# Scale and bias of a turned layer norm on ScalarE in place of VectorE, and the gelu table loaded earlier, in a two-layer gated block on eight cores

## The chip, the cores and the metric

The kernel runs on the 8 cores of one Trainium2 chip. Each core holds its own 2 of the 16 sequences and runs the same program; the cores don't talk to each other. The time is device microseconds of the slowest core, for one execution. TensorE (PE in the rows) multiplies matrices, VectorE (DVE), ScalarE (ACT) and GpSimd (POOL) work element by element, and SyncE (SP) starts the transfers. Each engine takes its own list of instructions in order and waits on semaphores for the others.

## The reference

The input has 16 sequences of 128 tokens with 128 features. Two cross-attention stages and a mixture of eight experts come first (about a third of the time). The last stage is a stack of six layers, each a local attention and a gated feed-forward; the change lies in the feed-forward:

```python
def shift_tokens(t):
    a, s = jnp.split(t, 2, -1)
    s = jnp.pad(s, ((0, 0), (1, 0), (0, 0)))[:, :-1]
    return jnp.concatenate([a, s], -1)

def ffn_layer(x, g, bln, W1, b1, W2, b2):
    mu = x.mean(-1, keepdims=True)
    var = ((x - mu) ** 2).mean(-1, keepdims=True)
    xn = (x - mu) / jnp.sqrt(var + 1e-05) * g + bln
    hg = xn @ W1 + b1
    a, gate = jnp.split(hg, 2, -1)
    return a * jax.nn.gelu(gate, approximate=False) @ W2 + b2

for i in range(DEPTH):
    x = attn_layer(shift_tokens(x), Wqkv[i], q_scale[i], k_scale[i], Wo[i]) + x
    x = ffn_layer(shift_tokens(x), ln_g[i], ln_b[i], W1[i], b1[i], W2[i], b2[i]) + x
```

Everything is float32 and 128x128 per sequence. The attention has 16 heads of 64 features and a window of 32 tokens.

## The kernel before

The work of the last stage is cut into 12 units: unit n is sequence n mod 2 in layer n div 2 (`UNITS = B * DEPTH` = 12). Each engine has its own loop over h that interleaves neighbouring units in an order written out by hand: in one turn of the loop an engine finishes unit n (softmax, attention output, norm, feed-forward) while the queries and keys of unit n+1 are being made. Nothing is planned by a program; the order of the calls in each engine's block is the order of the instructions.

The part around the change is this chain. `attended` (DVE) adds the attention output to the residual; `shifted` (PE) shifts the tokens; `moments_out` (DVE) takes mean and variance; `root_of_variance` (POOL) takes the root; `normed` (DVE) subtracts the mean and multiplies by the root, into `xn`. `normed_turned` (PE) transposes `xn` into a bank of PSUM, and `normed_out` takes it from there to SBUF as `xnT`, multiplying by g and adding b, which after the transpose are one number per partition (the columns L_G and L_B of `LC`). `gate_up` (PE, line 947) multiplies `xnT` by the gate's half of W1; `gelus` (ACT) applies gelu; `linear_up` (PE, line 953) makes the other half; `gated` (DVE) multiplies the two.

The same engines meanwhile carry the next unit's attention. `queries_normed` (DVE, line 1601) scales its queries and `keys_normed` (DVE, line 1609) its keys, after POOL has added their two rotated parts (`turned`, line 639, semaphore `kaddB`). `scores` (PE, line 961 for the band that masks, line 967 for queries by keys) waits for `kn`, which `keys_normed` sets, and its results go through `maxima` (DVE, line 1637) to `exps` (ACT, line 1275). The order around it is, on DVE, with `last` unit n and `late` unit n+1:

```python
                if 1 <= last < UNITS:
                    normed(last)
                    normed_out(last)
                if 2 <= late < UNITS:
                    keys_normed(late)
```

and on PE `normed_turned`, `gate_up`, `scores`, `linear_up`. For n = 0 the same three DVE calls stand ahead of the loop. So `normed_out` of unit n stands ahead of `keys_normed` of unit n+1 eleven times (n = 0 to 10), and once, for n = 11, with nothing behind it.

On ScalarE each function needs its table in place. A load is inserted by the compiler ahead of the first activation that isn't in the table present; `gelu_table` and `exp_table` are one-column activations on zeros whose use is that the load comes with them. `v1` and `v0` are the two halves of the values, which `values_out` copies out of PSUM; `v1` lies in the bank that `next_residual` writes later.

Of the kernel before, what the change touches and what calls it, by code (L numbers as in the profile page):

```python
# [24 lines left out]
ALU = mybir.AluOpType  # L25
ACT = mybir.ActivationFunctionType
# [4 lines left out]
B = B_ALL // CORES  # L31
# [42 lines left out]
UNITS = B * DEPTH  # L74
L_G, L_B, L_BA, L_BG, L_QK = 0, 1, 2, 2 + FC, 2 + 2 * FC
# [101 lines left out]
def flamingo(nc, a, out):  # L177

    with ExitStack() as ctx:
        def sb(name, shape, dt=F32):  # L180
            return ctx.enter_context(nc.sbuf_tensor(name, shape, dt))

        def sem(name):
            return ctx.enter_context(nc.semaphore(name))
# [36 lines left out]
        LC = sb("LC", [128, DEPTH, L_ALL])  # L221
# [121 lines left out]
        def blocks(p):  # L343
# [22 lines left out]
        xnT = sb("xnT", [D, T])  # L366
# [5 lines left out]
        done = {name: sem(name) for name in (  # L372
            "xsT", "kA", "kB", "qA", "qB", "ksqA", "ksqB", "qsqA", "qsqB", "kmA", "kmB", "qmA", "qmB", "kaddA", "kaddB", "qaddA", "qaddB", "ss",
# [6 lines left out]
        bank = {"xT": pC[:, 1, 0:T], "qA": pC[:, 0, :], "qB": pC[:, 1, :], "kA": pC[:, 0, :], "kB": pC[:, 1, :], "ss": pC[:, 1, 0:T], "ss_step": pC[:, 1, T:2 * T], "v0": pC[:, 0, :],  # L380
                "v1": pC[:, 1, :], "qr": pAB[:, :, 0:T], "kr": pAB[:, :, T:2 * T], "O0": pD[:, 0, :], "O1": pD[:, 1, :], "y": pD[:, 0, 0:D], "sh": pD[:, 0, D:2 * D],
                "xnT": pD[:, 0, 2 * D:3 * D], "hg": pD[:, 1, :], "ha": pD[:, 0, :], "z": pD[:, 0, 3 * D:4 * D]}
# [7 lines left out]
        def eight(j):  # L390

            return slice(8 * E * j, 8 * E * j + 8 * E)

        def chunks(x):
            return x.rearrange("p (c t) -> p c t", t=T)
# [90 lines left out]
        def unit(n):  # L486

            return n % B, n // B, (n // B) % 2
# [253 lines left out]
        def _(pe):  # L742
# [333 lines left out]
            def next_residual(n):  # L1076

                pe.wait_ge(done["xab"], n + 1)
                if n + B < UNITS:
                    pe.wait_ge(done["vo1"], n + B)  # L1080
                    pe.matmul(bank["xT"][0:64], xab[:, 0:64], ident[:], start=True, stop=False, skip_group_check=True)
                    ins = pe.matmul(bank["xT"][64:128], xab[:, 64:128], shift[:], start=True, stop=False, skip_group_check=True)
                    ins.then_inc(done["zx"], 1)
# [117 lines left out]
            for h in range(3, UNITS + 3):  # L1201
                mid, old, late = h - 1, h - 2, h - 3
# [36 lines left out]
        def _(act):  # L1239
            def values_out(n, j):  # L1240

                act.wait_ge(done[f"v{j}"], n + 1)
                act.copy(v[:, n % 2, eight(j)], bank[f"v{j}"]).then_inc(done[f"vo{j}"], 1)  # L1243

            def gelu_table(n):

                act.activation(warm[:, 1:2], zeros[:, 0:1], ACT.Gelu)

            def gelus(n):

                l = unit(n)[1]
                act.wait_ge(done["hg"], n + 1)
                for c in range(FC):
                    act.activation(gate[:, c, :], bank["hg"][:, 128 * c:128 * c + 128], ACT.Gelu, bias=LC[:, l, L_BG + c:L_BG + c + 1]).then_inc(done["gelu"], 1)

            def exp_table(n):

                act.activation(warm[:, 0:1], zeros[:, 0:1], ACT.Exp)

            def x_out_turned(n):  # L1260

                act.wait_ge(done["zT"], n + 1)
                act.copy(xsT[:], bank["xT"]).then_inc(done["xsT"], 1)  # L1263

            def squared(n, x, half):

                name = "qk"[x], "AB"[half]
                act.wait_ge(done[name[0] + name[1]], n + 1)
                act.activation(sq[:, 2 * x + half, :], rows(n, name[0] + name[1]), ACT.Square).then_inc(done[name[0] + "sq" + name[1]], 1)  # L1269

            def exps(n, g):

                act.wait_ge(done[f"neg{g}"], n + 1)
                for h in range(4 * g, 4 * g + 4):
                    ins = act.activation(prob[:, h, :], group(g)[:, 128 * (h % 4):128 * (h % 4) + 128], ACT.Exp, bias=nm[:, h:h + 1],  # L1275
                                         accum_out=psums[:, h:h + 1])
                ins.then_inc(done[f"e{g}"], 1)
# [7 lines left out]
            def attended_out(n, j):  # L1285

                act.wait_ge(done[f"O{j}"], n + 1)
                act.copy(oT[:, 4 * j:4 * j + 4, :], chunks(bank[f"O{j}"])).then_inc(done[f"oT{j}"], 1)
# [238 lines left out]
            for h in range(3, UNITS + 3):  # L1527
                mid, old, late = h - 1, h - 2, h - 3
                if late < UNITS:
                    exps(late, 2)  # L1530
                if old < UNITS:
                    x_out_turned(old)
                if late < UNITS:
                    exps(late, 1)
                    exps(late, 0)
                if old < UNITS:
                    squared(old, 0, 1)
                    squared(old, 0, 0)
                if late < UNITS:
                    exps(late, 3)  # L1540
                if old < UNITS:
                    squared(old, 1, 0)
                    squared(old, 1, 1)
                if late < UNITS:
                    probs_turned_out(late, 0)
                    probs_turned_out(late, 2)
                    probs_turned_out(late, 1)
                    probs_turned_out(late, 3)
                    attended_out(late, 0)
                    attended_out(late, 1)  # L1550
                if old < UNITS:
                    values_out(old, 1)
                if late < UNITS:
                    gelus(late)
                if old < UNITS:
                    gelu_table(old)
                if mid < UNITS:
                    exp_table(mid)
                if old < UNITS:
                    values_out(old, 0)  # L1560

        @block.vector
        def _(dve):
# [48 lines left out]
            def normed(n):  # L1612

                dve.wait_ge(done["root"], n + 1)
                dve.tensor_scalar(xn[:], bank["sh"], mv[:, 0:1], mv[:, 3:4], ALU.subtract, ALU.mult).then_inc(done["xn"], 1)

            def normed_out(n):

                l = unit(n)[1]
                dve.wait_ge(done["xnT"], n + 1)  # L1620
                dve.tensor_scalar(xnT[:], bank["xnT"], LC[:, l, L_G:L_G + 1], LC[:, l, L_B:L_B + 1], ALU.mult, ALU.add).then_inc(done["xnTo"], 1)  # L1621

            def gated(n):

# [537 lines left out]
            moments_out(0)  # L2162
            queries_normed(1)
            normed(0)
            normed_out(0)
            keys_normed(1)

            for h in range(3, UNITS + 4):
                old, late, last = h - 2, h - 3, h - 4
                if 1 <= last < UNITS:  # L2170
                    normed(last)
                    normed_out(last)
                if 2 <= late < UNITS:
                    keys_normed(late)
                if 1 <= late < UNITS:
                    maxima(late, 2)
                if 0 <= last < UNITS:
                    gated(last)
                if 1 <= late < UNITS:
                    maxima(late, 1)  # L2180
                    sums_inverted(late, 2)
                    maxima(late, 0)
                    maxima(late, 3)
                    sums_inverted(late, 1)
                if 0 <= last < UNITS:
                    x_out(last)
                if 1 <= late < UNITS:
                    sums_inverted(late, 0)
                if 2 <= old < UNITS:
                    multiplied(old, 0, 1)  # L2190
                    multiplied(old, 0, 0)
                if 1 <= late < UNITS:
                    sums_inverted(late, 3)
                if 2 <= old < UNITS:
                    multiplied(old, 1, 1)
                    multiplied(old, 1, 0)
                    norms_inverted(old)
                if 1 <= late < UNITS:
                    attended(late)
                    moments_out(late)  # L2200
                if 2 <= old < UNITS:
                    queries_normed(old)
# [120 lines left out]
```

## Time and profile before

| what | value |
|---|---|
| median of 3 runs | 448.94 us (448.54 to 449.51) |
| the profiled execution's own time | 447.79 us |
| its span, first to last instruction, slowest core | 446.0 us (the cores: 442.3 to 446.0) |
| busy share of the span: PE, DVE, ACT, POOL | 80%, 64%, 57%, 40% |
| granted TensorE clock, mean of the slowest core | 0.977 |
| time of one unit in the steady part of the last stage | 22.90 us |

The time is that of the whole launch, the span what lies between the first and the last instruction on the slowest core; they differ by 1.8 us. A busy share is a mean over stages with different limits, so what a change is worth is read from the stretch in which it lies. All rows here are of core 3, the slowest.

### The profile page before, as it was taken

What the parts mean: (1) busy time and instruction counts of PE and PEld (TensorE: products, weight loads), DVE (VectorE), ACT (ScalarE), POOL (GpSimd) and SP (SyncE); (2) the same over time, 40 slices, a digit from 0 to 9 for tenths busy, and PEclk for the clock granted to TensorE, in tenths of its full rate; (3) what the DMA queues carried; (4) which work ended last, traced back from release to release, by engine and by line L of the source; (5) the groups of instructions that cost most, each with busy time, mean ns of one, the idle gap of its engine ahead of it and who ended that gap; (6) DMA issues with size and microseconds to landing.
All of it is one profiled execution on the core that took longest, in us unless ns stands there. A gap on an engine that the chain in (4) does not pass through costs nothing.

```text
span 446.0 us, 9898 instructions; the slowest of 8 cores (442.3 to 446.0 us)
## 1 busy us (share of the span) xinstructions
PE 357.9 (80%) x3902; PEld 287.1 (64%) x3902; DVE 283.4 (64%) x751; ACT 256.3 (57%) x806; POOL 176.9 (40%) x187
## 2 busy tenths in 40 slices
PE   0041896779888688999999999999999898989887
PEld 0020756569677457786777767686868586868686
DVE  0777759464454864758585757676767575757562
ACT  4942111146673426585858576766767585849472
POOL 0009201224044163676372727282726253534400
PEclk9999999599999996999999999999999999999999
DMA  4998000000001600000060007000700060000000
GB/s 102 270 336 331 3 0 1 1 0 1 1 2 32 211 2 1 1 3 1 32 212 1 1 2 243 1 1 1 243 1 2 2 242 2 1 1 1 1 7 8
DMA packets 4323, 25.78 MB, mean 58 GB/s; under 512 B 971, under 2 KB 2228, under 8 KB 3252
## 3 DMA queue, kind: packets, MB, share of 16 engines
q1 hardware_dynamic: 4276, 25.14, 17.0%
q8 instruction: 31, 0.51, 0.4%
q14 instruction: 16, 0.13, 0.1%
HBM read 25.01 MB, written 0.13 MB: 56 GB/s over the span
## 4 chain that ended last, share of the span: by engine, by line
PE 39%; ACT 18%; DVE 12%; issue 2%; POOLq 0%; POOL 0%; ACTq 0%
ACT arena L1275 13%; PE pAB L967 6%; PE pD L1056 6%; PE pD L1065 5%; PE pC L1012 5%; ACT arena L1269 3%; DVE arena L1609 3%; PE pC L1021 3%; PE pAB L961 3%; DVE nm L1637 2%; PE pAB L1044 2%; PE pAB L1033 2%; PE pAB L885 1%; DVE xnT L1621 1%; PE pD L1073 1%
## 5 line engine op out<-in xcount | busy, mean ns | idle before, releaser
L645 POOL TENSOR_TENSOR arena<-arena,rsum 128x512 f32<-128x512 f32 x44 | 45.7, 1040 | 103.7 <-DVE rsum L1651 103.7
L1275 ACT ACTIVATE arena<-pAB,nm 128x128 f32<-128x128 f32 x192 | 68.4, 394 | 20.6 <-DVE nm L1637 20.6
L639 POOL TENSOR_TENSOR arena<-arena 128x512 f32<-128x512 f32 x48 | 60.0, 1269 | 19.6 <-DVE arena L1571 19.6
L1637 DVE TENSOR_REDUCE nm<-pAB 128x4 f32<-128x512 f32 x48 | 31.6, 680 | 39.4 <-PE pAB L967 39.4
L1275 ACT ACTIVATION_READ_ACCUMULATOR arena<-pAB,nm 128x1 f32 x192 | 44.9, 234 | 0.0
L1243 ACT COPY arena<-pC 128x512 f32<-128x512 f32 x24 | 13.9, 578 | 52.1 <-PE pC L1012 52.1
L1571 DVE TENSOR_TENSOR arena<-pC,tables 128x1024 f32<-128x1024 f32 x26 | 30.6, 1220 | 4.8 <-ACT arena L1269 4.8
L747 PE MATMUL pAB<-ident_sb,XD 128*128 128x128 f32 x2 | 0.9, 446 | 37.9 <-DVE XD L174 37.9
L1571 DVE TENSOR_TENSOR arena<-pD,tables 128x1024 f32<-128x1024 f32 x22 | 25.9, 1220 | 5.0 <-ACT arena L1269 5.0
L1044 PE MATMUL pAB<-ident_sb,arena 128*128 128x128 f32 x192 | 27.6, 276 | 0.2
L1283 ACT COPY arena<-pAB 128x512 f32<-128x512 f32 x46 | 26.0, 676 | 3.0 <-PE pAB L1044 2.1
L1006 PE MATMUL pC<-xsT,WL 128*128 128x128 f32 x208 | 26.2, 280 | 1.5 <-ACT xsT L1263 1.5
L967 PEld LDWEIGHTS pAB<-arena 32*128 32x128 f32 x768 | 23.8, 196 | 5.1 <-issue 5.1
L1006 PEld LDWEIGHTS pC<-xsT,WL 128*128 128x128 f32 x208 | 24.9, 196 | 2.3 <-ACT xsT L1263 1.2
L967 PE MATMUL pAB<-arena 32*128 32x128 f32 x768 | 26.2, 287 | 0.0
L747 PEld LDWEIGHTS pAB<-ident_sb,XD 128*128 128x128 f32 x2 | 0.4, 180 | 38.7 <-issue 38.7
L1056 PE MATMUL pD<-arena 128*64 128x128 f32 x384 | 24.7, 277 | 0.5
L1012 PE MATMUL pC<-WL,xsT 128*128 128x512 f32 x48 | 24.8, 637 | 0.2 <-DVE rnT L1593 0.2
L1065 PE MATMUL pD<-WL,arena 128*128 128x128 f32 x192 | 24.6, 281 | 0.0
L1420 ACT ACTIVATE arena<-pD,CO 128x128 f32<-128x128 f32 x64 | 18.1, 367 | 10.8 <-PE pD L877 8.1
L1065 PEld LDWEIGHTS pD<-WL,arena 128*128 128x128 f32 x192 | 22.3, 191 | 2.1 <-issue 1.9
L1056 PEld LDWEIGHTS pD<-arena 128*64 128x64 f32 x384 | 21.1, 136 | 3.9 <-issue 2.7
(333 smaller groups left out, 885.9 us busy)
## 6 DMA issues: line engine op xcount, KB each, us to landing
WL<-w_l SPq DMA_DIRECT2D x6, 2624.0 KB, 11.3
arena<-mw SPq DMA_DIRECT2D x1, 2048.0 KB, 15.9
WL<-mw SPq DMA_DIRECT2D x1, 2048.0 KB, 21.5
W<-w SPq DMA_DIRECT2D x1, 972.0 KB
R<-r SPq DMA_DIRECT2D x1, 840.0 KB, 7.9
W<-w SPq DMA_DIRECT2D x1, 568.0 KB, 9.2
rope_sb<-rope SPq DMA_DIRECT2D x1, 384.0 KB
B<-l_b SPq DMA_DIRECT2D x1, 384.0 KB
```

The source lines that it names most:

```text
L639: pool.tensor_tensor(r[:, 4 * x + 1 + half, :], r[:, 4 * x + 1 + half, :], r[:, 4 * x + 3 * (1 - half), :], ALU.add).then_inc(done[f"{name ...
L645: pool.tensor_tensor(prob[:, in_group(g), :], prob[:, in_group(g), :], rsum[:, in_group(g)].unsqueeze(2).to_broadcast([T, 4, T]), ALU.mult ...
L967: ins = pe.matmul(group(g)[:, 128 * c:128 * c + 128], r[at, 1 + half, c, :], r[at, 5 + half, c, :], start=False, stop=(c == 3 and half == ...
L1006: ins = pe.matmul(rows(n, name)[:, 128 * c:128 * c + 128], weight(n, W_QKV + x * INNER + 512 * half + 128 * c, 128), xsT[:], start=True, s ...
L1012: pe.matmul(bank[f"v{j}"], xsT[:], weight(n, W_QKV + 2 * INNER + 512 * j, 512), start=True, stop=True).then_inc(done[f"v{j}"], 1)
L1044: ins = pe.transpose(group(g)[:, 128 * i:128 * i + 128], prob[:, 4 * g + i, :], ident[:])
L1056: ins = pe.matmul(bank[f"O{j}"][o:o + E, at:at + T], v[:, n % 2, E * h:E * h + E], probT[:, h, :], start=True, stop=True)
L1065: ins = pe.matmul(bank["y"], oT[:, c, :], weight(n, W_O + D * c, D), start=(c == 0), stop=(c == 7))
L1275: ins = act.activation(prob[:, h, :], group(g)[:, 128 * (h % 4):128 * (h % 4) + 128], ACT.Exp, bias=nm[:, h:h + 1], accum_out=psums[:, h:h ...
L1283: act.copy(probT[:, in_group(g), :], chunks(group(g))).then_inc(done[f"p{g}"], 1)
L1571: dve.tensor_tensor(out_, src, tab, ALU.mult).then_inc(done[f"{name}m{b}"], 1)
L1637: dve.tensor_reduce(nm[:, in_group(g)], chunks(group(g)), AX.X, ALU.max, negate=True).then_inc(done[f"neg{g}"], 1)
```

## The change

`normed_out` moves from DVE to ACT as an `Identity` activation whose scale and bias are the same two columns. It stands behind `values_out` of the first values half and ahead of `gelus`. The small `gelu_table` call, which stood behind `gelus`, now stands ahead of `values_out`. PE's wait for `vo1` in `next_residual` is dropped: ACT now sets `xnTo` after that copy, and `gate_up` waits for it.

```diff
                 pe.wait_ge(done["xab"], n + 1)
                 if n + B < UNITS:
-                    pe.wait_ge(done["vo1"], n + B)
                     pe.matmul(bank["xT"][0:64], xab[:, 0:64], ident[:], start=True, stop=False, skip_group_check=True)
...
+            def normed_out(n):
+
+                l = unit(n)[1]
+                act.wait_ge(done["xnT"], n + 1)
+                act.activation(xnT[:], bank["xnT"], ACT.Identity, bias=LC[:, l, L_B:L_B + 1], scale=LC[:, l, L_G:L_G + 1]).then_inc(done["xnTo"], 1)
+
...
                     attended_out(late, 0)
                     attended_out(late, 1)
+                    gelu_table(late)
                 if old < UNITS:
                     values_out(old, 1)
                 if late < UNITS:
+                    normed_out(late)
                     gelus(late)
-                if old < UNITS:
-                    gelu_table(old)
...
-            def normed_out(n):
-
-                l = unit(n)[1]
-                dve.wait_ge(done["xnT"], n + 1)
-                dve.tensor_scalar(xnT[:], bank["xnT"], LC[:, l, L_G:L_G + 1], LC[:, l, L_B:L_B + 1], ALU.mult, ALU.add).then_inc(done["xnTo"], 1)
...
             normed(0)
-            normed_out(0)
             keys_normed(1)
...
                     normed(last)
-                    normed_out(last)
                 if 2 <= late < UNITS:
```

On VectorE, in one turn of the loop, from the queries of unit n+1 (line 1601; 1606 after the change) to the first maxima. `waits` are the semaphores of an instruction; `arena` holds the queries and keys. Before:

```order
L1601 SCALAR_TENSOR_TENSOR arena<-pAB,arena 128x512 [waits qaddA,kr]
L1601 SCALAR_TENSOR_TENSOR arena<-pAB,arena 128x512
L1615 TENSOR_SCALAR xn<-pD,mv 128x128 [waits root]
L1621 TENSOR_SCALAR xnT<-pD,LC 128x128 [waits xnT]
L1609 SCALAR_TENSOR_TENSOR arena<-pAB,arena 128x512 [waits kaddB]
L1609 SCALAR_TENSOR_TENSOR arena<-pAB,arena 128x512
L1637 TENSOR_REDUCE nm<-pAB 128x4 [waits S]
```

After:

```order
L1606 SCALAR_TENSOR_TENSOR arena<-pAB,arena 128x512 [waits qaddA,kr]
L1606 SCALAR_TENSOR_TENSOR arena<-pAB,arena 128x512
L1620 TENSOR_SCALAR xn<-pD,mv 128x128 [waits root]
L1614 SCALAR_TENSOR_TENSOR arena<-pAB,arena 128x512 [waits kaddB]
L1614 SCALAR_TENSOR_TENSOR arena<-pAB,arena 128x512
L1636 TENSOR_REDUCE nm<-pAB 128x4 [waits S]
```

The instruction that waits for the transpose is gone, and the keys follow `xn` with only POOL's `kaddB` to wait for.

On ScalarE, in one turn, from the attention outputs (line 1288; 1293 after) to the gelus and the table behind them. Before:

```order
L1288 COPY arena<-pD 128x512 [waits O0]
L1288 COPY arena<-pD 128x512 [waits O1]
L1243 COPY arena<-pC 128x512 [waits v1]
L1254 ACT_TABLE_LOAD
L1254 ACTIVATE gate<-pD,LC 128x128 [waits hg]
L1254 ACTIVATE gate<-pD,LC 128x128 x2
L1247 ACTIVATE warm<-zeros 128x1
L1258 ACT_TABLE_LOAD
```

After, up to the gelus (there line 1259):

```order
L1293 COPY arena<-pD 128x512 [waits O0]
L1293 COPY arena<-pD 128x512 [waits O1]
L1252 ACT_TABLE_LOAD
L1252 ACTIVATE warm<-zeros 128x1
L1242 COPY arena<-pC 128x512 [waits v1]
L1248 ACTIVATE xnT<-pD,LC 128x128 [waits xnT]
L1259 ACTIVATE gate<-pD,LC 128x128 [waits hg]
```

The load of the gelu table stands ahead of the values copy instead of behind it, the number of loads in a turn is as before (one for gelu, one for exp), and `xnT` has no load between it and the gelus.

## Rows read from the trace of the kernel before

**Rows 1.** The page's head: the span of the slowest core.

```profile
span 446.0 us, 9898 instructions; the slowest of 8 cores (442.3 to 446.0 us)
```

**Rows 2.** Busy time by stretch: ten consecutive units, first and last.

```profile
core 3: us, PE busy (x) PEld busy (x) DVE busy (x) ACT busy (x) POOL busy (x), PEclk, DMA share, GB/s
189.55:212.45 22.90, 21.17 (x255) 16.75 (x255) 15.48 (x36) 15.93 (x53) 16.71 (x19) 1.00 0.01 2
...
395.65:418.55 22.90, 21.17 (x255) 16.75 (x255) 15.48 (x36) 15.93 (x53) 10.08 (x10) 1.00 0.00 1
```

**Rows 3.** The chain that ended last: start us, us, engine, tile, line.

```profile
281.24 1.21 DVE arena L1609 x2
282.58 1.02 PE pAB L961 x4
...
304.14 1.21 DVE arena L1609 x2
```

**Rows 4.** Timeline of one unit: start us, us, engine, line; [idle before <-releaser].

```profile
272.27 0.66 PE L1044 MATMUL pAB<-ident_sb,arena 128*128 128x128 f32 x4
272.97 2.08 PE L1056 MATMUL pD<-arena 128*64 128x128 f32 x32
275.09 0.58 ACT L1288 COPY arena<-pD 128x512 f32<-128x512 f32 x1 [0.40 <-PE pD L1056]
279.43 1.27 POOL L639 TENSOR_TENSOR arena<-arena 128x512 f32<-128x512 f32 x1
279.82 0.58 ACT L1243 COPY arena<-pC 128x512 f32<-128x512 f32 x1 [4.15 <-PE pC L1012]
280.42 1.28 ACT L1254 ACT_TABLE_LOAD   x1
280.48 0.31 PE L1090 MATMUL pD<-ident_sb,xn 128*128 128x128 f32 x1
280.83 0.41 DVE L1621 TENSOR_SCALAR xnT<-pD,LC 128x128 f32<-128x128 f32 x1 [0.42 <-PE pD L1090]
281.15 1.28 DVE L1609 SCALAR_TENSOR_TENSOR arena<-pAB,arena 128x512 f32<-128x512 f32 x2
281.29 0.94 PE L947 MATMUL pD<-xnT,WL 128*128 128x128 f32 x6 [0.51 <-DVE xnT L1621]
282.26 0.88 ACT L1254 ACTIVATE gate<-pD,LC 128x128 f32<-128x128 f32 x3 [0.56 <-PE pD L947]
282.58 1.02 PE L961 MATMUL pAB<-band_sb,identb_sb 128*128 128x512 bf16 x4 [0.35 <-DVE arena L1609]
283.53 2.07 PE L967 MATMUL pAB<-arena 32*128 32x128 f32 x64
286.39 0.37 ACT L1275 ACTIVATE arena<-pAB,nm 128x128 f32<-128x128 f32 x1 [1.18 <-DVE nm L1637]
```

**Rows 5.** Waits over the whole run: us in total, times, longest.

```profile
PE pAB L961 <- DVE arena L1609: 3.9, 11, 0.4
```

**Rows 6.** ACT's 128x128 activations by line: min/median/max ns, first and last start.

```profile
L1299 ACT ACTIVATE tables<-pAB x2: 258/268/277, 30.1 to 50.7; 128x128 f32<-128x128 f32 x2
L1254 ACT ACTIVATE gate<-pD,LC x36: 358/367/369, 190.7 to 441.6; 128x128 f32<-128x128 f32 x36
L1436 ACT ACTIVATE arena<-pAB,CO x2: 367/367/367, 118.7 to 145.6; 128x128 f32<-128x128 f32 x2
L1348 ACT ACTIVATE arena<-tables,CO x8: 491/498/506, 13.3 to 15.4; 128x128 f32<-128x128 f32 x8
```

**Rows 7.** Timeline, expert stage: a hand-over from ACT to PE.

```profile
94.30 0.27 ACT L1403 COPY arena<-pAB 128x128 f32<-128x128 f32 x1 [1.37 <-PE pAB L855]
...
94.62 1.16 PE L877 MATMUL pD<-arena 128*128 128x128 f32 x8 [0.35 <-ACT arena L1403]
```

**Rows 8.** Timeline of the tail, unit 11.

```profile
438.23 0.55 POOL L655 TENSOR_TENSOR mv<-mv,minus_half 128x1 f32<-128x1 f32 x1 [1.02 <-DVE mv L1680]
438.81 0.41 DVE L1615 TENSOR_SCALAR xn<-pD,mv 128x128 f32<-128x128 f32 x1 [0.66 <-POOL mv L655]
...
439.65 0.41 DVE L1621 TENSOR_SCALAR xnT<-pD,LC 128x128 f32<-128x128 f32 x1 [0.42 <-PE pD L1090]
440.11 0.94 PE L947 MATMUL pD<-xnT,WL 128*128 128x128 f32 x6
```

## The prediction, made before the changed kernel ran

> **What bounds the kernel now.** I read the views from the coarse to the fine. The head of the page gives the span, 446.0 us [rows 1]. The busy time by stretch shows that the last stage is a machine with one period: ten units in a row take 22.90 us each, with PE busy 21.17 us, DVE 15.48 and ACT 15.93, at a granted clock of 1.00 [rows 2]. No engine is full: PE has 1.73 us of gaps in each unit, so the period is set by a loop of hand-overs, and only what lies on that loop counts. The chain that ended last names it: DVE's keys (line 1609) at 281.24, then PE's band and scores (lines 961, 967), and again line 1609 at 304.14, one period of 22.90 later [rows 3]. In between the chain runs through maxima, exps, the attention's products and the residual; I take those as they are, since the change touches none of them. The list of waits prices the one link of interest: PE's line 961 waited for DVE's keys 11 times, 3.9 us together, 0.35 each [rows 5]. The timeline of one unit shows why the keys are late [rows 4]. `xn` is transposed by 280.48 + 0.31 = 280.79; DVE stands idle 0.42 us for that, then does `normed_out` at 280.83 for 0.41, and only then the keys, 281.15 to 282.43. POOL's half of the keys was ready at 279.43 + 1.27 = 280.70. PE meanwhile does `gate_up` from 281.29 to 282.23 and idles until 282.58.
>
> **The change, part by part.** One unit, in the clock of [rows 4].
>
> *The keys on DVE.* Without `normed_out` ahead, the keys wait only for POOL's 280.70. The hand-over from POOL to DVE took 438.81 - (438.23 + 0.55) = 0.03 us [rows 8]; from DVE's keys to PE it took 282.58 - 282.43 = 0.15, the most that I allow for POOL's too. So the keys start at 280.73 to 280.85, end 1.28 later at 282.01 to 282.13, and PE may start line 961 0.15 after that: 282.16 to 282.28.
>
> *The new activation on ACT.* It is of a kind that no row shows: PSUM source, 128x128, with both scale and bias from a column. An activation with neither took 268 ns (line 1299), one with a bias column 367 (lines 1254, 1436) [rows 6]. If the second column comes free, it takes 0.37; if it costs what the first one did, 367 + 99 = 0.47 (an estimate from these rows); the slowest activation of this size with a column, from SBUF with strided output, took 0.50 (line 1348), and with another 0.10 that is 0.60, my upper end. I take 0.47, since the two nearest kinds differ by just such a column. It starts when DVE's did, 280.83: ACT also starts 0.03 after PE's end (gelu at 282.26 after line 947's 282.23). The hand-over from ACT to PE took 94.62 - 94.57 = 0.05 [rows 7], as DVE's does here (281.24 to 281.29). So `gate_up` starts at 281.35 and ends at 282.29, against 282.23 now; with 0.37 it ends at 282.19, with 0.60 at 282.42.
> The Trainium skill, page "ScalarE: Activation LUTs", section "What ACT_TABLE_LOAD costs", puts an activation at 186 ns + 0.833 ns per element with immediate operands, and 93 ns more for each column operand. By it this one would take an estimated 479 ns and the sum below would be 0.1 us smaller in all. For one column it says 387 where the trace has 367. The same page's "Rules for kernel authors" sends multiply and add to VectorE, which speaks against the change; as to the instruction alone the rows agree with it (0.41 on DVE, 0.47 on ACT).
>
> *PE.* Line 961 now stands behind two things, `gate_up` and the keys. Where nothing is missing, PE's pieces overlap by 0.07 (line 961 ends 283.60, 967 starts 283.53); a piece with several semaphores, as line 961 has, started 0.04 after the one ahead of it at worst here (line 1044 ends 272.93, 1056 starts 272.97). So behind `gate_up` it starts at 282.22 to 282.33, and with the keys' 282.16 to 282.28 I take 282.26. That is 0.32 us ahead of 282.58. The ends: activation of 0.37 and no bubble, 282.16, a gain of 0.42; activation of 0.60 and a bubble, 282.46, a gain of 0.12.
>
> *Does the gain stay?* Everything behind line 961 moves with it: scores, maxima, `linear_up`, exps, and by them the next unit. What could hold it back is what doesn't pass through line 961. On ACT that is gelus, exp table and the second values copy; ACT idled 1.18 us for the maxima before exps [rows 4], so it has room for the 0.32, and for the 0.06 by which gelus start later, before the small call taken from behind them is counted. `gated` uses the gelus only after `linear_up`, over 3 us later. The weights' transfers start from a semaphore of the feed-forward and shift along.
>
> *The table.* Now the load of gelu's table lies at 280.42 to 281.70, under the wait for `hg`. In the new place it runs from about 275.67 to 276.95, after the attention output's copy (275.09 + 0.58) and in a gap of 4.15 us that ends at 279.82. Cost nothing, cover 2.9 us. Without the move the load would sit at 280.42 ahead of the new activation and delay `gate_up` by 0.87 us. The values copy ends at 280.40, 0.43 ahead of when the activation may start.
>
> *The dropped wait on PE* had long been met (the copy ended 280.40, the piece runs about 6 us later): nothing either way, at most a few hundredths.
>
> *The tail.* For unit 11 no keys follow. `gate_up` at 440.11 starts 0.05 later because of the longer activation [rows 8]; -0.04 to +0.19 by the ends.
>
> **The sum.** 11 x 0.32 = 3.5 us, less 0.05: 3.5 us. The profiled execution took 447.79, 1.15 under the median of the runs and 1.8 over its span; so 444.3 for it (span 442.5), and for a median like the one shown 448.94 - 3.5 = 445.4.
>
> **The rivals.**
> *A, the forecast*: 0.22 to 0.42 a unit, 2.4 to 4.6 us, 444.3 to 446.5. For it: the 0.35 us wait stands in every unit with the same size, and POOL is ready early. Chance 0.78.
> *B, the activation is long* (0.60 or so): 0.12 to 0.23 a unit, 446.4 to 447.6. For it: nobody has timed this kind here. Against: the two kinds from PSUM are far shorter. Chance 0.08.
> *C, given back or never there*: the gap before line 961 is PE's own (its two waits and a weight load in bf16), or another path turns up with little slack. If the gap stays 0.35 after `gate_up`, each unit is 0.06 longer, 11 x 0.06 = 0.7, 449.6; if half of the gain is lost to another path, 447.2. Against the first: the chain and the waits both give the keys, and pieces with as many semaphores start within 0.04 of their forerunner. Chance 0.06 for the first, which is no change within 0.2%, and 0.04 for the second.
> *D, slower*: `Identity` isn't served from gelu's table on the chip and a load of 1.28 us comes between the transpose and `gate_up`. It decides from about 0.38 us on; 1.28 would put line 961 at 282.26 + 1.28 = 283.54, 0.96 later than now, 11 times, 459.5. Against: the compiled order of the changed kernel has no load there, and in the kernel before the bias-adding line 1436 ran in 367 ns between gelus. Chance 0.04 with whatever else of this size lies on ACT's side.
>
> **How the numbers follow.** The time is A's, 445.4. The range takes A and most of B: 444.3 to 446.8 leaves out the upper part of B, C and D, somewhat under 2 in 10. 0.2% of the time is 0.9 us, about what a measurement of this kernel can tell from no change. A, B and half-lost C are over it: 0.90. C's first form is same, 0.06; D slower, 0.04.
>
> **What would show it.** In the profile after: ten units of about 22.58 us instead of 22.90; DVE's keys starting with POOL's end (0.05 to 0.15 behind it) and no longer behind the transpose; ACT's new activation at 0.47; PE's gap before line 961 gone or under 0.1, its releaser no longer DVE's keys; the gelu table's load in the idle stretch ahead of the values copy; ACT's idle before exps still over 0.7. I am wrong if the gap before line 961 is still 0.3, or if the time lost there comes back as a wait before line 1275, 1021 or 1056.

## The result: 443.94 us against 448.48, a little more than was forecast

The changed kernel took 443.94 us (median of 6 runs, 442.90 to 445.47), the kernel before 448.48 in the 6 runs beside it (three of them those shown at first, with a median of 448.94). The ratio is 0.9903, with a 95% interval of 0.9875 to 0.9930. The forecast was 445.4 with a range of 444.3 to 446.8: the direction and the way the gain comes about held, one bound in the forecast was set too late and so the gain too small, and the time lies 0.4 us under the range.

Ratios here and below leave out the executions in which one die or both ran at a lower granted clock and longer: one of x7 (482.25 us), one of x8 (454.91), and two of the kernel before that were run beside x5 to x8 (464.40 and 464.63).

The head of the page and the busy time by stretch after, which answer to [rows 1] and [rows 2] (us, then each engine's busy time, PEclk, DMA):

```profile
span 442.5 us, 9889 instructions; the slowest of 8 cores (438.2 to 442.5 us)
```

```profile
191.57:214.01 22.44, 21.00 (x257) 16.74 (x256) 15.07 (x34) 16.52 (x53) 16.25 (x18) 1.00 0.01 2
214.01:236.52 22.51, 21.07 (x257) 16.76 (x255) 15.16 (x34) 16.52 (x53) 11.86 (x12) 1.00 0.35 121
...
393.98:416.46 22.48, 21.04 (x257) 16.75 (x256) 15.16 (x34) 16.52 (x53) 10.07 (x10) 1.00 0.01 1
```

A unit takes 22.5 us where it took 22.90 [rows 2]. DVE lost 0.3 us of busy time a unit and ACT gained 0.6, which matters to neither: the shorter period comes out of PE's idle time, which fell from 22.90 - 21.17 = 1.73 us to 22.51 - 21.07 = 1.44. The other 0.1 is PE's busy time, 21.17 before: as the timeline below shows, line 961 now starts 0.12 ahead of the end that the profile gives for `gate_up` (280.70 + 0.94), and that stretch is counted once.

The timeline of one unit after, the same place as [rows 4] (all times 0.64 us smaller up to the transpose):

```profile
274.45 0.59 ACT L1293 COPY arena<-pD 128x512 f32<-128x512 f32 x1 [0.39 <-PE pD L1056]
275.05 1.28 ACT L1252 ACT_TABLE_LOAD   x1
276.34 0.20 ACT L1252 ACTIVATE warm<-zeros 128x1 f32<-128x1 f32 x1
278.79 1.27 POOL L639 TENSOR_TENSOR arena<-arena 128x512 f32<-128x512 f32 x1
279.18 0.59 ACT L1242 COPY arena<-pC 128x512 f32<-128x512 f32 x1 [2.64 <-PE pC L1012]
279.84 0.31 PE L1089 MATMUL pD<-ident_sb,xn 128*128 128x128 f32 x1
280.09 1.29 DVE L1614 SCALAR_TENSOR_TENSOR arena<-pAB,arena 128x512 f32<-128x512 f32 x2 [0.32 <-POOL arena L639]
280.19 0.46 ACT L1248 ACTIVATE xnT<-pD,LC 128x128 f32<-128x128 f32 x1 [0.42 <-PE pD L1089]
280.70 0.94 PE L947 MATMUL pD<-xnT,WL 128*128 128x128 f32 x6 [0.55 <-ACT xnT L1248]
281.52 1.02 PE L961 MATMUL pAB<-band_sb,identb_sb 128*128 128x512 bf16 x4
281.67 0.89 ACT L1259 ACTIVATE gate<-pD,LC 128x128 f32<-128x128 f32 x3 [1.02 <-PE pD L947]
282.48 2.07 PE L967 MATMUL pAB<-arena 32*128 32x128 f32 x64
285.33 0.37 ACT L1280 ACTIVATE arena<-pAB,nm 128x128 f32<-128x128 f32 x1 [0.79 <-DVE nm L1636]
```

The reader is to see three things. DVE's keys (now line 1614) start at 280.09, 0.03 behind POOL's end, while the transpose is still running. ACT's activation (line 1248) and the keys run side by side where `normed_out` and the keys ran one after the other. And line 961 (`scores`) has lost its "[0.35 <-DVE arena L1609]": it starts 1.68 us after the transpose's start, where it took 282.58 - 280.48 = 2.10 [rows 4]. That is the whole 0.42 us.

The chain after, which answers to [rows 3], names other pieces at this place:

```profile
278.09 1.91 PE pC L1012 x4
280.70 0.94 PE pD L947 x6
281.64 0.91 PE pAB L961 x4
282.55 2.04 PE pAB L967 x64
```

The keys have left it; it goes through `gate_up`. Yet in this unit the keys hold line 961 a little longer than `gate_up` does, as x6 shows below; the chain names only one of two bounds that lie 0.05 us apart.

### The profile page after: what moved, and what is told of

The parts are those of the page before. It is cut to its first block, busy times and chain, and to the rows that moved or that the text cites. A ratio compares the mean times of both kernels' runs of the same rounds, so it can differ in the third digit from the quotient of the medians.

```text
span 442.5 us, 9889 instructions; the slowest of 8 cores (438.2 to 442.5 us)
## 1 busy us (share of the span) xinstructions
PE 358.8 (81%) x3902; PEld 289.2 (65%) x3902; DVE 279.2 (63%) x739; ACT 263.7 (60%) x819; POOL 176.9 (40%) x187
## 4 chain that ended last, share of the span: by engine, by line
PE 52%; ACT 26%; DVE 15%; issue 3%; POOL 2%; DMA 1%; SPq 0%; POOLq 0%; DVEq 0%; ACTq 0%
ACT arena L1280 13%; PE pD L1056 6%; PE pAB L967 6%; PE pD L1065 5%; PE pC L1012 5%; ACT arena L1274 3%; PE pD L877 3%; PE pC L1021 3%; PE pAB L885 3%; PE pD L947 3%; PE pAB L961 2%; DVE nm L1636 2%; PE pAB L1044 2%; PE pAB L1033 2%; PE pC L801 2%
## 5 line engine op out<-in xcount | busy, mean ns | idle before, releaser
L1006 PE MATMUL pC<-xsT,WL 128*128 128x128 f32 x208 | 27.1, 286 | 1.5 <-ACT xsT L1268 1.5
L1006 PEld LDWEIGHTS pC<-xsT,WL 128*128 128x128 f32 x208 | 25.9, 202 | 2.3 <-ACT xsT L1268 1.2
L967 PEld LDWEIGHTS pAB<-arena 32*128 32x128 f32 x768 | 22.5, 186 | 5.1 <-issue 5.1
L967 PE MATMUL pAB<-arena 32*128 32x128 f32 x768 | 24.8, 276 | 0.0
```

Of the source, the lines that this page charges most:

```text
L967: ins = pe.matmul(group(g)[:, 128 * c:128 * c + 128], r[at, 1 + half, c, :], r[at, 5 + half, c, :], start=False, stop=(c == 3 and half == ...
L1006: ins = pe.matmul(rows(n, name)[:, 128 * c:128 * c + 128], weight(n, W_QKV + x * INNER + 512 * half + 128 * c, 128), xsT[:], start=True, s ...
```

## The experiments

Each unit's length is read from the starts of line 961, first and last, ten units apart. For before it is (419.98 - 190.98) / 10 = 22.90, for the changed kernel (416.46 - 191.57) / 10 = 22.49. In the times of whole runs 0.4 us a unit is 1%, and the intervals there are 0.17% to 0.34% to either side; in the traces the two kernels that change nothing (x1, x3) repeat their unit within 0.02 us.

Three theories stood at first. **Theory 1**: everything comes from DVE, where `normed_out` no longer holds up the keys. **Theory 2**: the table load and the small call have left ACT's path between gelus and exps. **Theory 3** gave the dropped wait on PE a part of it, the 0.08 us a unit by which the gain was larger than forecast.

**x1, the table's move alone, on the kernel before.**

```diff
                     attended_out(late, 1)
+                    gelu_table(late)
                 if old < UNITS:
                     values_out(old, 1)
...
-                if old < UNITS:
-                    gelu_table(old)
```

> The kernel before with one part of the change: the small gelu call moves ahead of the first values copy, normed_out stays on VectorE. Theory 1 (the whole gain comes from taking normed_out out of the queue ahead of the keys on VectorE): the load was hidden before and is hidden now, so a unit stays 22.90 us and the time within 0.2% of before. Theory 2 (the gain comes from the table load and the small call leaving ScalarE's path between gelus and exps): a unit drops towards 22.50 us and the time by about 4.4 us.

Measured: ratio 0.9993 (0.9976 to 1.0010). First and last start of line 961:

```profile
190.71 1.02 PE L961 MATMUL pAB<-band_sb,identb_sb 128*128 128x512 bf16 x4 [0.35 <-DVE arena L1608]
...
419.71 1.02 PE L961 MATMUL pAB<-band_sb,identb_sb 128*128 128x512 bf16 x4 [0.35 <-DVE arena L1608]
```

229.00 / 10 = 22.90 us a unit, and the wait for the keys stands as it was. Theory 2 falls.

**x2, the changed kernel with the small gelu call where it was.**

```diff
                     attended_out(late, 1)
-                    gelu_table(late)
...
                     gelus(late)
+                if old < UNITS:
+                    gelu_table(old)
```

> The changed kernel with the small gelu call back behind the gelus. The compiled order puts the load behind the new activation and ahead of the gelus, not ahead of the activation as the prediction had it. Theory 1: load from 280.65 to 281.93 in the clock of the changed kernel, gelus 0.28 us later than now, ScalarE's idle before exps shrinks from 0.79 to about 0.4 us, a unit stays 22.50 us, ratio to before 0.990. Theory 2 (the table's move carries the gain): a unit goes back to about 22.90 us. The prediction's own sentence (load ahead of the activation, 0.87 us) would give 23.3 us or more.

Measured: ratio 0.9902 (0.9870 to 0.9934), and (415.44 - 190.49) / 10 = 22.50 us a unit. ACT in one unit (its trace is of another core, so the clock is another):

```profile
279.13 0.46 ACT L1248 ACTIVATE xnT<-pD,LC 128x128 f32<-128x128 f32 x1 [0.42 <-PE pD L1089]
279.61 1.28 ACT L1259 ACT_TABLE_LOAD   x1
...
280.90 0.88 ACT L1259 ACTIVATE gate<-pD,LC 128x128 f32<-128x128 f32 x3
281.67 0.21 ACT L1252 ACTIVATE warm<-zeros 128x1 f32<-128x1 f32 x1
281.88 1.28 ACT L1263 ACT_TABLE_LOAD   x1
...
284.29 0.37 ACT L1280 ACTIVATE arena<-pAB,nm 128x128 f32<-128x128 f32 x1 [0.43 <-DVE nm L1637]
```

The load now starts behind the new activation: there is none ahead of it, so `Identity` runs with the exp table still in place. It covers itself with `gate_up`; gelus are 0.3 us late, and ACT still idles 0.43 us before exps instead of 0.79. The table's half of the change is worth nothing in either direction, and only widens ACT's reserve.

**x3, the dropped wait put back.**

```diff
                 if n + B < UNITS:
+                    pe.wait_ge(done["vo1"], n + B)
```

> The changed kernel with TensorE's wait for vo1 in next_residual put back. Theory 1: long met, nothing, a unit stays 22.50 us within 0.02. Theory 3 (the surplus over the forecast, 0.08 us a unit, comes from the dropped wait): a unit 22.58 us.

Measured: ratio 0.9910 (0.9878 to 0.9942), and (416.28 - 191.22) / 10 = 22.51 us a unit: nothing beyond the 0.02 of scatter, where Theory 3 wanted 22.58. Theory 3 falls.

**x4, the same two calls in the other order, both on VectorE.**

```diff
                     normed(last)
-                    normed_out(last)
                 if 2 <= late < UNITS:
                     keys_normed(late)
+                if 1 <= last < UNITS:
+                    normed_out(last)
...
```

The same swap is made for n = 0, ahead of the loop.

> The kernel before with only the order of two calls on VectorE changed: keys_normed first, normed_out behind it, both on VectorE. Theory 1 (it takes the second engine): the keys end early but normed_out starts only behind them, at 281.3 where it now starts at 280.2 in the clock of the changed kernel; gate_up runs from 281.76, line 961 at 282.58 instead of 281.52, so a unit is about 23.5 us, the time about 7 us over before (ratio 1.015). Rival (the order alone would do, since the keys are what the scores wait for): a unit 22.50 us, ratio 0.990.

Measured: ratio 1.0118 (1.0088 to 1.0148), and (426.17 - 191.60) / 10 = 23.46 us a unit. The first of the ten takes 23.08, the nine behind it (426.17 - 214.68) / 9 = 23.50 each, which is the expected 0.60 over before. Why the first is shorter was not looked into. Over the whole run it is 1.2%, 5 to 6 us (the expected 7 us was too much).

```profile
282.53 0.31 PE L1090 MATMUL pD<-ident_sb,xn 128*128 128x128 f32 x1
282.78 1.29 DVE L1609 SCALAR_TENSOR_TENSOR arena<-pAB,arena 128x512 f32<-128x512 f32 x2 [0.32 <-POOL arena L639]
283.99 0.40 DVE L1621 TENSOR_SCALAR xnT<-pD,LC 128x128 f32<-128x128 f32 x1
284.44 0.94 PE L947 MATMUL pD<-xnT,WL 128*128 128x128 f32 x6 [1.60 <-DVE xnT L1621]
285.21 1.03 PE L961 MATMUL pAB<-band_sb,identb_sb 128*128 128x512 bf16 x4
```

The keys start as early as in the changed kernel, but now `normed_out` is behind them and PE idles 1.60 us for it. So it isn't the order alone that pays: the two have to run on two engines. Theory 1 stands.

What was open after these four was the size. The forecast had line 961 held by `gate_up` at 282.22 or later, in the clock of [rows 4]; it came at 282.16. Three theories: held by `gate_up` alone (G), by the keys alone with `gate_up` far behind (K), or a tie of the two (T).

**x5, the keys made ready earlier.**

```diff
-                if 2 <= old < UNITS:
-                    attended_kept(old)
-                    root_of_variance(old)
                 if 3 <= mid < UNITS:
                     turned(mid, 1, 1)
+                if 2 <= old < UNITS:
+                    attended_kept(old)
+                    root_of_variance(old)
```

> The changed kernel with GpSimd's last sum for the keys moved ahead of its two small calls (kept residual, root), so that VectorE's keys start right behind xn, about 0.4 us earlier than now. Theory G (behind the change TensorE's line 961 is held by gate_up alone, 0.12 us ahead of its end): a unit stays 22.50 us. Theory K (it is held by the keys, 0.14 us behind their end): a unit drops, by up to 0.4 us. Theory T (a tie of both within 0.02): stays 22.50.

Measured: ratio 0.9888 (0.9863 to 0.9913), and (413.99 - 189.33) / 10 = 22.47 us a unit.

```profile
277.40 1.28 DVE L1614 SCALAR_TENSOR_TENSOR arena<-pAB,arena 128x512 f32<-128x512 f32 x2
277.56 0.31 PE L1089 MATMUL pD<-ident_sb,xn 128*128 128x128 f32 x1
277.91 0.46 ACT L1248 ACTIVATE xnT<-pD,LC 128x128 f32<-128x128 f32 x1 [0.42 <-PE pD L1089]
278.42 0.94 PE L947 MATMUL pD<-xnT,WL 128*128 128x128 f32 x6 [0.55 <-ACT xnT L1248]
279.19 1.03 PE L961 MATMUL pAB<-band_sb,identb_sb 128*128 128x512 bf16 x4
```

The keys end 0.42 us earlier against the transpose (1.12 us behind its start at 277.56, where the changed kernel has 1.54), and line 961 gains only 0.05: it now starts 0.77 after `gate_up`'s start, where in the changed kernel it was 0.82. The up to 0.4 of Theory K is not there. Of the unit the gain is 0.02 by the ten units, no more than the scatter; by the last nine alone x5 has 22.47, the changed kernel 22.49, and x2, x3 and x6 have 22.50 to 22.51, so it is small but there.

**x6, the new activation made short** (the norm's scale and bias are left out).

```diff
-                act.activation(xnT[:], bank["xnT"], ACT.Identity, bias=LC[:, l, L_B:L_B + 1], scale=LC[:, l, L_G:L_G + 1]).then_inc(done["xnTo"], 1)
+                act.activation(xnT[:], bank["xnT"], ACT.Identity).then_inc(done["xnTo"], 1)
```

> The changed kernel with the new activation as a plain Identity: scale and bias of the norm are left out, so the activation has no column operands and should take about 0.27 us instead of 0.46. Theory G: gate_up is 0.19 us earlier and so is line 961, a unit 22.31 us. Theory K: 22.50. Theory T: 22.50 too, since the keys then hold line 961.

Measured: ratio 0.9894 (0.9860 to 0.9927), and (415.85 - 190.98) / 10 = 22.49 us a unit, as without the edit.

```profile
279.14 0.31 PE L1089 MATMUL pD<-ident_sb,xn 128*128 128x128 f32 x1
279.38 1.29 DVE L1614 SCALAR_TENSOR_TENSOR arena<-pAB,arena 128x512 f32<-128x512 f32 x2 [0.32 <-POOL arena L639]
279.48 0.28 ACT L1248 ACTIVATE xnT<-pD 128x128 f32<-128x128 f32 x1 [0.41 <-PE pD L1089]
279.81 0.94 PE L947 MATMUL pD<-xnT,WL 128*128 128x128 f32 x6 [0.37 <-ACT xnT L1248]
280.82 1.02 PE L961 MATMUL pAB<-band_sb,identb_sb 128*128 128x512 bf16 x4
```

`gate_up` starts 0.19 earlier against the transpose (0.67 behind its start instead of 0.86), line 961 not at all (1.68 in both): 1.01 behind `gate_up`'s start, 0.15 behind the keys' end (279.38 + 1.29). Theory G falls.

**x7, both edits** (the norm's scale and bias are left out).

> Both of the two edits: keys early and the plain activation (scale and bias of the norm left out). Theory T: only together do they pay, a unit 22.31 us, ratio to before 0.986. Theory G: 22.31, as with the plain activation alone. Theory K: 22.1 or what the keys alone gave.

Measured: ratio 0.9848 (0.9817 to 0.9880), and (414.62 - 191.95) / 10 = 22.27 us a unit.

```profile
279.42 1.28 DVE L1614 SCALAR_TENSOR_TENSOR arena<-pAB,arena 128x512 f32<-128x512 f32 x2
279.92 0.28 ACT L1248 ACTIVATE xnT<-pD 128x128 f32<-128x128 f32 x1 [0.42 <-PE pD L1089]
280.25 0.94 PE L947 MATMUL pD<-xnT,WL 128*128 128x128 f32 x6 [0.37 <-ACT xnT L1248]
281.02 1.03 PE L961 MATMUL pAB<-band_sb,identb_sb 128*128 128x512 bf16 x4
```

Only together do they pay 0.22 us a unit (0.19 was expected), and line 961 again stands 0.77 behind `gate_up`'s start, 0.32 behind the keys' end. So there are two bounds, keys' end plus 0.15 and `gate_up`'s start plus 0.77, and the later one holds. In the unit of the changed kernel they lie at 281.38 + 0.15 = 281.53 and 280.70 + 0.77 = 281.47: the keys are the later by about 0.05. It is nearly the tie of Theory T, which had the two within 0.02.

**x8, a version meant to beat both.** On the changed kernel: POOL's sum for the keys, then the root, then the kept residual; `xn` between the two halves of the queries on DVE; and the transpose ahead of the second values product on PE.

```diff
-                    attended_kept(old)
-                    root_of_variance(old)
                 if 3 <= mid < UNITS:
                     turned(mid, 1, 1)
+                if 2 <= old < UNITS:
+                    root_of_variance(old)
+                    attended_kept(old)
...
                     values(old, 1)
-                    values(old, 0)
                 if late < UNITS:
                     normed_turned(late)
+                if old < UNITS:
+                    values(old, 0)
+                if late < UNITS:
                     gate_up(late)
...
                     ins = dve.scalar_tensor_tensor(q, spread(n, "qr"), NORM_MOST, q, ALU.min, ALU.mult)
+                    if i == 1 and n >= 2:
+                        normed(n - 1)
...
+                    dve.wait_ge(done["xab"], n + 1)
...
-                if 1 <= last < UNITS:
+                if last == UNITS - 1:
                     normed(last)
```

The last two edits follow from the others: in the last two units VectorE waits for the kept residual (`xab`), which POOL now makes later, and `normed` stays in its old place only for the last unit.

> A version meant to beat both: the changed kernel with xn computed between the two halves of the queries on VectorE, the transpose ahead of the second values product on TensorE so that this product covers the new activation, and GpSimd's sum for the keys first, then the root, then the kept residual. By the rows of the changed kernel: xn at 278.85, transpose at 279.31, values product to 280.5, gate_up from 280.45, keys done at 281.08, line 961 at 281.27 instead of 281.52. A unit 22.25 us, ratio to before about 0.985. Rival: the gap moves to another hand-over (ahead of the transpose, 279.0 to 279.3) and a unit stays 22.5.

Measured: ratio 0.9814 (0.9785 to 0.9843), and (413.27 - 191.50) / 10 = 22.18 us a unit, where 22.25 was expected.

```profile
277.89 0.41 DVE L1624 TENSOR_SCALAR xn<-pD,mv 128x128 f32<-128x128 f32 x1
278.22 0.68 DVE L1608 SCALAR_TENSOR_TENSOR arena<-pAB,arena 128x512 f32<-128x512 f32 x1
278.36 0.33 PE L1089 MATMUL pD<-ident_sb,xn 128*128 128x128 f32 x1 [0.18 <-DVE xn L1624]
278.52 1.02 PE L1012 MATMUL pC<-WL,xsT 128*128 128x512 f32 x2
278.72 0.46 ACT L1250 ACTIVATE xnT<-pD,LC 128x128 f32<-128x128 f32 x1
278.81 1.28 DVE L1618 SCALAR_TENSOR_TENSOR arena<-pAB,arena 128x512 f32<-128x512 f32 x2
279.38 0.83 PE L947 MATMUL pD<-xnT,WL 128*128 128x128 f32 x6
280.24 1.02 PE L961 MATMUL pAB<-band_sb,identb_sb 128*128 128x512 bf16 x4
```

PE's idle time around the new activation (0.55 us in the changed kernel) is gone, since the values product runs there; what is left is 0.18 ahead of the transpose. Line 961 is again 0.15 behind the keys' end. It leaves nothing of the computation out and beats both kernels: its interval lies wholly under the changed kernel's (0.9875 to 0.9930).

## Why the prediction was right or wrong, step by step

- *The loop and its link.* Right: ten units of one length, and PE's 0.35 us wait for the keys was the link; it is gone from the waits of the changed kernel.
- *The keys on DVE.* Right. The start 0.03 behind POOL's end (280.09 against 278.79 + 1.27) and the hand-over of 0.14 to PE put line 961 at 282.16 in the old clock, the early end of the step's range of 282.16 to 282.28.
- *The new activation.* Right: 0.47 taken, 0.46 measured. Without its columns it took 0.28 (x6), so the two cost 0.09 each. The Trainium skill, page "ScalarE: Activation LUTs", section "What ACT_TABLE_LOAD costs", gives 93 ns for each column operand; x6 against the changed kernel agrees with it.
- *PE, line 961 behind `gate_up`.* **This step failed.** It read from the trace that two pieces of PE overlap by 0.07, or stand 0.04 apart at worst, and got 282.22 to 282.33. With nothing else missing, line 961 starts 0.77 after `gate_up`'s start (x4, x5, x7), that is 0.17 before the end which the profile gives for `gate_up`, or 282.11 in the old clock with the activation as measured. So `gate_up` wasn't the bound, the keys were (x6), and the gain is 0.42 where 0.32 was taken: the term is 11 x 0.41 = 4.5 us instead of 3.5. The overlap had been read between other pieces, behind line 961's bf16 products and behind line 1044's four float32 transposes, not behind `gate_up`. The trace of the kernel before had the right figure: in the tail another piece of PE, line 953, follows `gate_up` with nothing missing, 440.88 - 440.11 = 0.77 after its start. This line stands behind the last one of [rows 8]:

```profile
440.88 0.83 PE L953 MATMUL pD<-xnT,WL 128*128 128x128 f32 x6
```

- *Does the gain stay?* Right. The period fell by 0.41 and ACT still idles 0.79 us before exps; PE's waits for ACT at line 1021 come to 3.8 us over the run where they were 3.7, and line 1056 has none.
- *The table.* Half right. The move costs nothing and its cover is there (275.05 to 276.33, ACT idle until 279.18). But the sentence on what it costs without the move was wrong: the load would not come ahead of the activation with 0.87 us, but behind it with nothing (x2). The Trainium skill, page "ScalarE: Activation LUTs", section "What ACT_TABLE_LOAD costs", gives about 1283 ns for a load and adds a drain of about 1380 ns to each switch of tables. The trace agrees with the first (1.28 us) and not with the second: the load starts 0.01 us behind the copy ahead of it (275.05 after 274.45 + 0.59) and the next activation 0.01 us behind the load (276.34 after 276.33).
- *The dropped wait.* Right, nothing (x3).
- *The tail.* Right. From the activation's start to `gate_up`'s it was 0.46 us [rows 8] and is 0.51:

```profile
436.13 0.46 ACT L1248 ACTIVATE xnT<-pD,LC 128x128 f32<-128x128 f32 x1 [3.13 <-PE pD L1089]
436.64 0.94 PE L947 MATMUL pD<-xnT,WL 128*128 128x128 f32 x6
```

- *The rivals.* B (a long activation) fell by the 0.46, C (PE's own gap, or given back) by the period and by x4, where the gap is gone though both calls stay on DVE; D by the absence of a load behind the transpose.
- *The time.* 445.4 against 443.94 is 1.46 us. 1.0 of it is the mis-sized term, and 0.46 is that the kernel before came out at 448.48 over six runs instead of the 448.94 from which the sum started. The lower end, 444.3, already had the gain of 0.42 a unit in it, taken from that higher start; with the start as measured it would have been 443.9. So most of the miss is the step on PE, and that the time fell outside the range is as much the start, for whose scatter the range allowed nothing. The forecast of the profile's span, 442.5, was met to the digit by luck: ten units are 4.1 us shorter instead of 3.2, but line 961 of the first unit comes at 191.57 where it came at 190.98, in spite of its own 0.42. The mean granted clock up to 189.70 was 0.82 in that execution and 0.95 in that of the kernel before; what the 1.0 us ahead of the units consists of was not traced further.

## What to carry to other kernels

An instruction that waits for another engine holds up all that stands behind it on its own engine. Before asking on which engine it runs faster, ask what is queued behind it and who waits for that: here a piece that is 0.05 us slower on its new engine saved 0.41 us a unit, because 1.28 us of work on the loop's path no longer stood behind its wait. Where two bounds came out within 0.1 us of each other here, moving one alone was worth next to nothing (x5 and x6 gave 0.02 and nothing, together 0.22), and the view of the chain named only one of them.

## What the runs showed of the hardware that was not expected

By how much a piece of PE overlaps the end that the profile gives for the one ahead of it depends on the pair: line 961 started 0.17 us before the given end of `gate_up` in x4, x5 and x7, where lines 961 and 967 overlap by 0.07 [rows 4]. For what stands behind a piece on PE, the distance from start to start of the same two pieces, or the nearest pair to them, is the safer reading.

An activation with scale and bias from columns took 458 ns (minimum 457, maximum 460, 12 times), one with neither 278 (12 times, x6), at 128x128 from PSUM.
